# Identity products on TensorE in the pauses of a four-layer mixer network

**Trace summary.** One profiled execution on the slowest core, in us unless ns is written; L12 is line 12 of the kernel. 1 busy time (PEld: TensorE's weight loads), 2 busy tenths in 40 slices (PEclk: granted clock), 3 DMA queues, 4 the chain that ended last, 5 costly groups with the idle time before them and its releaser, 6 DMA issues. The chain is left out here.

```text
span 797.9 us, 12861 instructions
## 1 busy us (share of the span) xinstructions
PE 667.6 (84%) x4034; PEld 556.1 (70%) x4034; DVE 387.6 (49%) x978; ACT 302.8 (38%) x604; POOL 227.6 (29%) x271
## 2 busy tenths in 40 slices
PE   4888985997996999948989983899994798998397
PEld 2476763895793899933677773899994367776296
DVE  4466736016246344423678756453450457875301
ACT  3334542323212444413345552335442253555223
POOL 5177610003000144432055300724434204541000
PEclk9989996898996999986899995899998589999599
DMA  3835631436006255432597403577753349840442
GB/s 90 195 107 151 163 80 45 114 100 146 1 1 177 77 153 147 114 64 49 168 233 212 101 17 105 156 190 187 175 119 51 67 127 251 226 109 1 114 114 70
DMA packets 94005, 95.14 MB, mean 119 GB/s; under 512 B 18881, under 2 KB 80212, under 8 KB 93944
## 3 DMA queue, kind: packets, MB, share of 16 engines
q1 hardware_dynamic: 80568, 75.11, 35.4%
q0 software_dynamic: 11712, 18.18, 11.1%
q10 hardware_dynamic: 1680, 1.28, 0.6%
HBM read 66.92 MB, written 27.84 MB: 119 GB/s over the span
## 5 line engine op out<-in xcount | busy, mean ns | idle before, releaser
L2038 POOL DMA_INDIRECT sum_scratch<-area,f_row_index x48 | 72.5, 1510 | 172.6 <-DVE area L1984 162.9
L897 DVE TENSOR_REDUCE neg_max<-psum 128x4 f32<-128x1024 f32 x72 | 87.9, 1221 | 30.5 <-PE psum L783 29.7
L1743 PE MATMUL psum<-w,area 128*112 128x192 f32 (+1 forms) x576 | 96.2, 326 | 0.0
L1743 PEld LDWEIGHTS psum<-w,area 128*112 128x112 f32 (+1 forms) x576 | 93.5, 183 | 0.0
L970 POOL TENSOR_TENSOR shift<-ident,neg_max 128x256 fp32r<-128x256 f32 x96 | 66.6, 705 | 83.5 <-DVE neg_max L897 52.3
L795 PE MATMUL psum<-q_parts,k_parts 128*128 128x256 f32 x288 | 78.5, 303 | 0.4
L796 PE MATMUL psum<-shift,ones_r 128*128 128x256 f32 x288 | 74.2, 289 | 0.0
L783 PE MATMUL psum<-k_parts,q_parts 128*128 128x256 f32 x288 | 53.1, 308 | 19.0 <-DMA k_parts<-k_scratch 8.2
L1842 DVE TENSOR_TENSOR q_parts<-w,q_parts 128x1536 fp32r<-128x1536 f32 x16 | 28.1, 1757 | 81.3 <-ACT q_parts L1772 81.3
L795 PEld LDWEIGHTS psum<-q_parts,k_parts 128*128 128x128 f32 x288 | 56.7, 197 | 10.7 <-issue 8.2
L360 PE MATMUL psum<-ident,x_norm 128*96 128x128 f32 x128 | 25.9, 344 | 45.1 <-DVE x_norm L330 44.8
(11 more groups left out here) (250 smaller groups left out, 1327.2 us busy)
## 6 DMA issues: line engine op xcount, KB each, us to landing
w<-in_f_w_dram SPq DMA_DIRECT2D x32, 576.0 KB, 4.6
w<-in_f_w_dram SPq DMA_DIRECT2D x16, 384.0 KB, 5.0
w<-in_f_w_dram SPq DMA_DIRECT2D x32, 192.0 KB, 5.5
q_parts<-q_scratch SPq DMA_DIRECT2D x32, 192.0 KB, 3.4
q_scratch<-area SPq DMA_DIRECT2D x22, 192.0 KB, 2.1
k_parts<-k_scratch SPq DMA_DIRECT2D x63, 64.0 KB, 3.1
q_parts<-q_scratch SPq DMA_DIRECT2D x32, 96.0 KB, 2.8
q_parts<-q_scratch SPq DMA_DIRECT2D x40, 64.0 KB, 3.2
```

Of the source, the lines that this page charges most:

```text
L897: ins = dve.tensor_reduce(most, ps[:, 0:2, :].rearrange("p b (c k) -> p (b c) k", c=2), AX_X, ALU.max, negate=True)
L1743: ins = pe.matmul(ps[0:R, 6 + c // 2, D * (c % 2):D * (c % 2 + 1)], x.hidden[:, fc, R * c:R * (c + 1)], net.w2[:, b, fc, :], start=(fc == ...
L2038: pool.indirect_dma_start(net.sum_dram[:, :], bass.IndirectOffsetOnAxis(ap=row_index[0:size, b, c:c + 1], axis=0), x.y[0:size, b, c, :], N ...
```

**Timings so far.**

- time, median of 3 runs: 801.71 us (799.64 to 802.29)
- the profiled execution: 799.5 us
- its span: 797.9 us
- PE busy: 667.6 us (84%) x4034
- DVE busy: 387.6 us (49%) x978
- ACT busy: 302.8 us (38%) x604
- granted TensorE clock, mean: 0.896

**Reference program.**

```python
def _layernorm(x, axis=-1, eps=1e-05):
    m = jnp.mean(x, axis=axis, keepdims=True)
    v = jnp.var(x, axis=axis, keepdims=True)
    return (x - m) / jnp.sqrt(v + eps)

# layers 0 and 3: one of 3 experts per image
scores = jax.nn.softmax(jnp.mean(x, axis=1) @ Wg.T, axis=-1)
...
# layers 1 and 2: two of 8 experts per token
probs = jax.nn.softmax(logits, axis=-1)
topv, topi = jax.lax.top_k(probs, K)
...
    h = jax.nn.relu(dispatched @ W1[e] + b1[e])
    expert_outputs = expert_outputs + sel * (h @ W2[e] + b2[e])
```

**Modification.** TensorE multiplies the 128 x 128 identity by itself into PSUM bank 3, which nobody reads, at fixed places of its stream; the products stand ahead of the waits. The norms leave bank 3 out and take other banks, with one wait more for ScalarE's copies. Norm 0 is left as it was, and norm 2 is made by the Fourier mixer without `tensor`. The counts sum to about 330 products.

```diff
+def keep_busy(net, pe, products):
+
+    for _ in range(products):
+        pe.matmul(net.psum[:, SPARE_BANK, 0:P], net.ident[:, :], net.ident[:, :], start=True, stop=True)
+
+
+SPARE_BANK = 3
+BETWEEN_QUARTERS = 4, 6
+AFTER_NORM = 3
+BEFORE_GATE = 12
+BEFORE_COUNT = 13
+BEFORE_MARKS = 30
+BEFORE_WEIGHTS = 28
+BEFORE_SPECTRUM = 18
+BEHIND_EXPERTS = 40
 class Norm:
-    BANKS = (0, 1), (4, 5), (3, 6), (0, 1)
+    BANKS = (0, 1), (4, 5), (6, 0), (1, 4)
     def __init__(self, net, n, gate=None, split=False):
+        self.warm = n > 0
     def tensor(self, pe):
         net = self.net
         for q in range(PAIRS_OF_TILES):
+            if q > 0 and self.warm:
+                keep_busy(net, pe, BETWEEN_QUARTERS[self.which])
             pe.wait_ge(self.normed, q + 1)
-            if q == 3:
-                pe.wait_ge(self.x_chan_ready, 2)
+            if q >= 2:
+                pe.wait_ge(self.x_chan_ready, q)
             self.turn(pe, q, self.BANKS[q])
             if self.gate and q > 0:
                 self.route(pe, q - 1)
         if self.gate:
             self.route(pe, PAIRS_OF_TILES - 1)
+        elif self.warm:
+            keep_busy(net, pe, AFTER_NORM)
@@ fourier_mixer
         def _(pe):
+            keep_busy(net, pe, BEFORE_SPECTRUM)
             for n in range(8):
@@ top1_feed_forward
         def _(pe):
+            keep_busy(net, pe, BEFORE_GATE)
             pe.wait_ge(gate_ready, 1)
...
                 prep.low_rank_products(pe)
+            keep_busy(net, pe, BEFORE_WEIGHTS // 2 if prep else BEFORE_WEIGHTS)
             pe.sem_inc(y_ps, START)
             pe.wait_ge(diff_ready, 1)
@@ moe_feed_forward
             n = TILES * E_MOE
+            keep_busy(net, pe, BEFORE_COUNT)
             pe.wait_ge(hot_ready, 1)
...
                 if turn_next:
+                    keep_busy(net, pe, BEFORE_MARKS)
                     pick_rows(r, 0)
...
             each_round(pe, one_round)
+            keep_busy(net, pe, BEHIND_EXPERTS)
             norm.tensor(pe)
```

**After the run.** The kernel needs nearly the same time, 0.44% less.

The changed kernel took 796.35 us (median; 793.41 to 801.27) where the kernel before took 799.56 us in the same series: a ratio of 0.9956, 95% interval 0.9939 to 0.9973. It is faster, by 0.4%: the medians are 3.2 us apart, and the ratio makes it 3.5 us. The profiled execution has a span of 794.2 us against 797.9 us, and a mean granted clock of 0.957 against 0.896.

The account below looks back on a forecast made before the run. TensorE's waits and half-clock work were taken to bound the places changed: 20.0 us gained in six stretches, perhaps 5 elsewhere, less 6 off the path and 1 to 2 for overruns, net about 17.5, so 784 us (775 to 795).

Parts of the forecast that it names:

- the pauses set the clock, and the work behind them gains: TensorE behind its waits: fillers keep the clock up, half-clock busy time halves; 20.0 us in six stretches, perhaps 5 elsewhere.
- what lies off the path: Transposes at VectorE's pace and low-rank products at 130 to 140 us, covered by the weight load: 6 us off the gain.
- the price of one product: One f32 identity product with 128 columns on TensorE: about 0.22 us at full clock, 0.44 us at half clock.
- the term for products that outlast their wait: In the norms, between quarters with gate products, fillers longer than their wait would cost 1 to 2 us.
- the largest pause: Behind the eight experts TensorE stands still up to 12.6 us; forty products, 8.9 us at full clock, mostly fit.
- The rival: From the experiments: low-clock work is mostly off the path; ratio to before 0.994 to 0.998; no chance given.
- The strongest way to the other side: Fillers too sparse: about 330 at 0.44 us, 145 us, outlast pauses, path some 15 us later, 817 us; slower 0.05.

**Why the prediction was wrong.**

The forecast was 784 us, some 17.5 us less, and the kernel came to 796.35 us, a gain of 3.2 us between the medians. The direction was right, the range (775 to 795 us) was missed.

**What was right: the pauses set the clock, and the work behind them gains.** The forecast put the gain at 25 us less 6 us for what lies off the path, 19 us. In the trace twelve stages, such as the first expert products of layers 0 and 3, the spectrum and the starts of the attentions, grew shorter by 228.8 - 210.5 = 18.3 us in all, and the mean granted clock rose from 0.896 to 0.957. That the sum comes within 1 us of the forecast is in part luck: the twelve are picked for having grown shorter, in one trace of each kernel, and the share off the path was a guess. The Fourier mixer's spectrum, for one, took 7.92 instead of 10.14 us. The Trainium skill, page "TensorE: Matmul & The Clock Gate", section "Part 1: The HAM clock gate (the "warmup" mystery)", says that "the default state is throttled, and activity releases the throttle"; this trace agrees with that rule, with 0.50 behind pauses before and mostly 0.8 to 1.0 at the same places after.

**What was right: the price of one product.** It was put at 0.22 us at full clock and 0.44 at half. Forty products at full clock took 9.10 us, 0.23 each, 14 that ran mostly at half took 5.79 us, 0.41 each, and all 328 took 87.5 us, 0.27 each.

**What failed: the term for products that outlast their wait, put at 1 to 2 us, was 17.4 us.** The forecast checked the fit at the largest pause, 12.6 us behind the experts, where 40 products (9.1 us) do fit, and priced overruns in the norms alone. Place by place, eight stages (from the first product of a stage to that of the next) grew by 115.0 - 97.6 = 17.4 us:
- the norms by 1.1 to 3.0 us each (7.9 us in five of them): the change puts six or four products ahead of every quarter but the first, and only some quarters had a pause. In norm 3, where gate products stand between the quarters, there was almost none (0.17 and 0.27 us), and the stage went from 10.64 to 13.63 us;
- the wait for the marks in layer 2 by 3.6 us: a pause of 8.7 us looks large enough for 30 products, but TensorE waits for a count in the middle of it, and the products, which stand behind that, could begin only when some 5 us were left. They took 9.07 us, the first 4.5 us of it at half clock, and VectorE then waited 4.05 us for TensorE;
- the wait for layer 0's first weights by 2.7 us: the clock had fallen to 0.50 during the low-rank products ahead, so 14 products took 5.79 us instead of some 3;
- the start of the spectrum by 3.1 us, of which 2.2 us came back as the spectrum ran faster.

So the stages that the products act on came to 18.3 - 17.4 = 0.9 us less. The trace is 3.7 us shorter than that of before, and 2.8 us of that lie in stretches in which no product stands.

**The main cause of the small gain, by experiment.** The gain of the higher clock lies on the path, and products that outlasted their pauses took nearly all of it back. Cutting the products in the norms and three single groups (ahead of the marks, of the spectrum and of layer 0's weights) towards the idle time at their places, 223 products instead of 328, gave 787.3 us, a ratio to before of 0.9849 (0.9808 to 0.9889), while the full change has 0.9956 (0.9939 to 0.9973). In the cut kernel's trace the eight stages sum to 96.8 us, below the 97.6 of before, and 14.9 us of the 18.3 us of gain are kept. These stages alone would make it 18.2 - 3.4 = 14.8 us faster than the changed kernel; the medians, of two series, give 9.0 us, and in the two traces 5.6 us of the difference lie in stretches without products, 3.6 us of them in layer 0's attention, which ends before the first product. The rival, that the work at low clock is off the path so that neither clock nor products matter, asked for no difference here. The other part of the change was ruled out too: with its other banks and waits but no product the kernel took 799.08 us, 0.9997 of before.

**What a part of the cut shows.** With only the products inside the norms cut the kernel took 796.7 us (0.9947, 0.9916 to 0.9977), the same as the full change within the measurement, where 6 us less had been expected. In its trace the eight stages did give back 6.5 us, but the twelve others lost 6.6 us, among them the start of layer 3's attention, 2.4 us. Scatter between single traces is as large as some of these: norm 3 to the counts took 12.44 us here and 10.82 us in the kernel with 223 products, though the same products stand there (granted clock of 236 to 248 us: 0.72 and 0.86). With only three single groups cut (marks, spectrum, layer 0's weights) it took 794.0 us (0.9919, 0.9889 to 0.9949). Beside the full change's 0.9956 the parts make 0.1% and 0.4%, together they make 1.1%. How the gain of the full cut divides between them, and why it is more than their sum, stays open: the intervals of the parts overlap.

**The strongest way to the other side**, products too sparse to hold the clock at 0.44 us each and 817 us, did not come: the clock rose, and they took 0.27 us. But its mechanism, a stream in order that is late at its next wait, is the one that took the gain back.

**What to carry to other kernels.**

Filler work costs nothing only up to the moment when its wait would have ended, and it must be sized place by place: from the first moment at which the engine can start it (behind any wait that stands before it), at the clock that holds there, to the release. The sum of idle time, or the largest pause, says nothing on that. After such a change look for the wait that has vanished: a short pause left ahead of the real work (0.60 us ahead of the gate's product in the changed kernel) is the sign that the filler fits, and no pause at all can be an overrun, which the engine on the other side then shows as a new wait (VectorE's 4.05 us at the marks).

**What the runs showed of the hardware.**

- The granted clock can fall while TensorE's rows show it busy. In the changed kernel it fell in the stretch from 130 to 134 us (mean 0.84), where TensorE was busy 3.63 of 4 us with gate products of 12 columns and low-rank products of 12 and 16 partitions. It stood at 0.50 through 5 us of identity products without a pause, and then rose. Whether the shape of the products ahead or the pause of 0.60 us before them brought it down, no run shows. Rows are windows of the changed kernel, all engines:

```profile
130.00:134.00 4.00, 3.63 (x16) 1.82 (x15) 3.09 (x14) 0.21 (x1) 0.00 (x0) 0.84 0.00 0
134.00:138.00 4.00, 2.96 (x9) 2.15 (x9) 1.51 (x6) 0.00 (x0) 0.00 (x0) 0.50 0.90 214
138.00:142.00 4.00, 4.00 (x19) 4.00 (x20) 0.00 (x0) 1.28 (x1) 0.00 (x0) 0.50 1.06 261
142.00:146.00 4.00, 4.00 (x23) 3.71 (x23) 0.00 (x0) 0.53 (x2) 0.00 (x0) 0.88 0.78 166
```

- Stretches in which no product stands differ between single profiles by more than the measured effect: they sum to 309.0 to 314.6 us in five profiled kernels (before, changed, and three with fewer products), a spread of 5.6 us where the change is worth some 3.2 us. The clearest case is the attention of layer 0, which ends before the first identity product: 103.5 to 107.1 us in the same five. The clock has a part in it: from 110 to 120 us, at the end of this attention, the granted clock is 0.83 in the trace of before and 1.00 in that of the changed kernel. A difference of two spans is no evidence at this size; the lengths of the touched stages and the series of runs are.
